# A graph attention layer with eight experts on eight cores: a new order of head and tail, and relus and the expert choice kept in PSUM banks

## The chip, the cores and the metric

The kernel runs on the 8 cores of one Trainium2 chip, one batch entry per core; the cores exchange nothing. The metric is device microseconds of the slowest core. Each core has TensorE (PE) for matmuls, VectorE (DVE), ScalarE (ACT) and GpSimd (POOL) for elementwise work, and SyncE (SP), which here issues nearly all transfers in the order in which they are written. Matmul results land in PSUM banks of 128 x 512 fp32 values; everything else lies in SBUF.

## The reference, cut to what matters

For each of 8 batch entries of 1024 tokens by 128 features:

```
xn  = layernorm(x)
q, k, v = xn Wq + bq, xn Wk + bk, xn Wv + bv          # 4 heads of 32
s   = clip(q k^T / sqrt(32), -10, 10), and -10 where adj == 0
ctx = softmax(s) v                                     # summed over 8 key blocks of 128
x1  = x + layernorm(ctx Wo + bo + xn) * gamma + beta
x2  = layernorm(x1)
g   = x2 Wg + bg + bias;  the two largest of 8 are kept, weights = softmax of those two
out = x1 + sum over experts e: weight_e * (relu(x2 W1_e + b1_e) W2_e + b2_e)
```

All experts are computed for all tokens; a token's weight is zero for the six that it did not choose. The hidden size of an expert is 256, two halves of 128.

## The kernel before, in words

The 1024 queries are two chunks of 512. For each chunk the 8 key blocks are taken in turn, which makes 16 **blocks** i. A block is: scores of four heads on PE (two pairs, `sc[0]` and `sc[1]`), two clips on DVE against a bound made from the adjacency (`make_bound`, two blocks at a time), two exponentials on ACT, sums and contexts on PE two blocks later, logarithm and reciprocal of the sums on ACT, and a normalisation on DVE three blocks later (`normalise`), whose result POOL adds up (`add_context`). There is no planner: the order of each engine is written out by hand, and semaphores join the engines.

Matmuls at full rate need operands split into an upper and a lower part. For scores, Q and K are laid as stacks of parts (`stack_q`, `stack_k`). The stacks of the first 512 tokens are made on PE (`turn_heads`) and copied out by ACT and DVE (`copy_stack`). Those of the second 512 tokens go through DRAM: `stack_end` on SP waits for the upper part (made by ACT, `upper_part`) and the lower part (DVE, `lower_part`), writes both, and loads them back in four pieces of 32 partitions. Blocks 4 to 7 need the end of stack_k, blocks 8 to 15 that of stack_q. The SP queue also carries x, eight adjacency loads of 512 KB, W1, and W2 in four pieces which overwrite W1's raw copy once POOL has split it (`weight_parts`).

Chunk 0's output projection, second norm and third norm run beside blocks 11 to 15. Then come `turn_x2` (transposes), `gates`, and `choose`, twelve small DVE steps that find each token's two experts, with one exponential on ACT between them (`exp_difference`); `turn_comb` and `spread_weight` bring the weights to all partitions, for experts 0 and 1 by a matmul into a bank, for the other six through DRAM (`spread_weights` on SP).

For each of 16 (chunk, expert) pairs n the stages are: `up` (six matmuls into `sc[n % 2]`), `relu` on ACT, `weighted` on DVE, `upper_hidden` on ACT, `lower_hidden` on POOL (its second half on DVE from n = 7), and `down` (six matmuls, added up over a chunk's experts in one bank). PE runs `up(n + 1)` and then `down(n - 2)`. Chunk 1's output projection stands behind `up(2)`, and its residual, norms, transposes, gates and choice are worked in between the experts of chunk 0. The relu (L765) writes an SBUF tensor, from which `weighted` (L1059) multiplies; the tensors of the choice, too, lie in SBUF, `before` in x2's place:

```
act.activation(act_r[n % 2][:, k, :], sc[n % 2][:, k, :], ACT.Relu, ...
dve.tensor_tensor(act_m[n % HIDS][:, k, :], act_r[n % 2][:, k, :], weight, ALU.mult)
```

`up(n)` waits until the relus of n - 2 have read the bank; `relu(n)` waits until both weightings of n - 2 are done.

## Time and profile before

| | us |
|---|---|
| median of 3 runs (range) | 155.8 (154.32 to 157.1) |
| profiled execution | 155.98 |
| its span on the slowest core, core 2 | 154.2 |
| spans of the 8 cores | 149.2 to 154.2 |
| busy on core 2: PE, DVE, ACT, POOL | 131.3, 125.5, 102.9, 85.8 |
| DMA moved | 14.29 MB |

A busy time is that of the instructions in the profiled execution on the slowest core; PE's counts pipelined matmuls with modelled ends. "L867" is line 867 of the kernel before. "out<-in" names what an instruction writes and reads; "x4" counts instructions. An entry in brackets is the idle time ahead of an instruction and what ended it.

### The profile page before, as it was taken

What the parts mean: (1) busy time and instruction counts of PE and PEld (TensorE: products, weight loads), DVE (VectorE), ACT (ScalarE), POOL (GpSimd) and SP (SyncE); (2) the same over time, 40 slices, a digit from 0 to 9 for tenths busy, and PEclk for the clock granted to TensorE, in tenths of its full rate; (3) what the DMA queues carried; (4) which work ended last, traced back from release to release, by engine and by line L of the source; (5) the groups of instructions that cost most, each with busy time, mean ns of one, the idle gap of its engine ahead of it and who ended that gap; (6) DMA issues with size and microseconds to landing.
All of it is one profiled execution on the core that took longest, in us unless ns stands there. A gap on an engine that the chain in (4) does not pass through costs nothing.

```text
span 154.2 us, 2131 instructions; the slowest of 8 cores (149.2 to 154.2 us)
## 1 busy us (share of the span) xinstructions
PE 131.3 (85%) x670; PEld 74.6 (48%) x670; DVE 125.5 (81%) x218; ACT 102.9 (67%) x166; POOL 85.8 (56%) x79
## 2 busy tenths in 40 slices
PE   5976899929999997996599969898978889999951
PEld 5954664222342332532112646465765557878640
DVE  1388899729599999999995582999999977999960
ACT  3125589944598896886488545779747699687711
POOL 7200999401775398935734242668996576636730
PEclk9999999975899999999959999999999999999985
DMA  4999313895999100000000000870000008600001
GB/s 89 225 288 333 141 60 134 187 245 201 215 210 348 47 0 0 2 0 0 4 0 0 0 2 9 166 242 0 0 2 0 0 25 206 254 0 0 2 0 68
DMA packets 6555, 14.29 MB, mean 93 GB/s; under 512 B 752, under 2 KB 1408, under 8 KB 6416
## 3 DMA queue, kind: packets, MB, share of 16 engines
q1 hardware_dynamic: 6256, 13.68, 30.9%
q10 hardware_dynamic: 288, 0.48, 1.9%
q8 instruction: 5, 0.08, 0.2%
q14 instruction: 6, 0.05, 0.1%
HBM read 12.55 MB, written 1.61 MB: 92 GB/s over the span
## 4 chain that ended last, share of the span: by engine, by line
PE 34%; DVE 23%; DMA 14%; issue 14%; POOL 7%; ACT 5%; SPq 2%; ACTq 0%; DVEq 0%; POOLq 0%
DVE clipped L867 7%; DMA adj<-in_adj 7%; PE scores L587 6%; POOL hid_lo L421 6%; PE pden L486 5%; DMA stack_k<-qk_parts 5%; PE pctx L496 5%; PE scores L476 4%; PE pden L623 3%; DVE weighted L1059 3%; DVE st L894 2%; DMA qk_parts<-k_hi 2%; PE pden L626 2%; DVE part_ctx L882 2%; ACT rden L701 1%
## 5 line engine op out<-in xcount | busy, mean ns | idle before, releaser
L421 POOL TENSOR_TENSOR hid_lo<-weighted,hid_hi 128x512 fp32r<-128x512 f32 x23 | 34.4, 1509 | 18.4 <-ACT hid_hi L773 18.4
L688 ACT ACTIVATE probs<-clipped 128x1024 f32<-128x1024 f32 x32 | 33.6, 1053 | 15.5 <-DVE clipped L867 15.4
L867 DVE SCALAR_TENSOR_TENSOR clipped<-scores,adj 128x1024 f32<-128x1024 f32 x32 | 37.7, 1213 | 6.3 <-PE scores L476 5.4
L339 POOL TENSOR_TENSOR ctxs<-ctxs,part_ctx 128x512 f32<-128x512 f32 x14 | 19.7, 1408 | 25.5 <-DVE part_ctx L882 25.3
L476 PE MATMUL scores<-stack_q,stack_k 128*128 128x512 f32 x64 | 22.5, 455 | 8.3 <-DVE clipped L867 4.6
L1059 DVE TENSOR_TENSOR weighted<-relu,spread 128x512 f32<-128x512 f32 x24 | 26.4, 1145 | 0.8 <-DMA spread<-comb_rows_dram 0.8
L773 ACT ACTIVATE hid_hi<-weighted 128x512 fp32r<-128x512 f32 x32 | 19.1, 632 | 6.8 <-DVE weighted L1059 6.6
L476 PEld LDWEIGHTS scores<-stack_q,stack_k 128*128 128x128 f32 x64 | 11.0, 201 | 24.3 <-DVE clipped L867 15.8
L765 ACT ACTIVATE relu<-scores,consts 128x512 f32<-128x512 f32 x32 | 20.2, 684 | 2.8 <-PE scores L587 2.8
L486 PE MATMUL pden<-probs,ones 128*32 128x512 f32 x128 | 18.8, 661 | 0.3 <-ACT lnden L695 0.3
L496 PE MATMUL pctx<-probs,v 128*32 128x512 f32 x128 | 18.4, 650 | 0.0
L587 PE MATMUL scores<-x_hi,w_hi 128*128 128x512 f32 x32 | 13.1, 409 | 0.0
L587 PE MATMUL scores<-x_lo,w_hi 128*128 128x512 f32 x32 | 12.7, 396 | 0.0
L587 PE MATMUL scores<-x_hi,w_lo 128*128 128x512 f32 x32 | 12.6, 395 | 0.0
L346 POOL TENSOR_TENSOR w_lo<-w_raw,w_hi 128x512 fp32r<-128x512 f32 x8 | 10.6, 1330 | 0.7
L882 DVE TENSOR_TENSOR part_ctx<-pctx,rden 128x512 f32<-128x512 f32 x14 | 9.5, 682 | 1.1 <-issue 1.1
L701 ACT ACTIVATE rden<-lnden 128x512 f32<-128x512 f32 x16 | 9.9, 620 | 0.1
L496 PEld LDWEIGHTS pctx<-probs,v 128*32 128x32 f32 x128 | 4.3, 118 | 11.3 <-issue 10.1
L695 ACT ACTIVATE lnden<-pden 128x512 f32<-128x512 f32 x16 | 9.3, 583 | 0.5 <-PE pden L486 0.5
L626 PE MATMUL pctx<-hid_lo,w_hi 128*128 128x512 f32 x16 | 6.7, 439 | 2.5 <-POOL hid_lo L421 2.5
L534 PE MATMUL misc<-ident 128*128 128x128 f32 x44 | 7.2, 340 | 1.6 <-POOL ident L367 1.6
L1067 DVE TENSOR_TENSOR hid_lo<-weighted,hid_hi 128x512 fp32r<-128x512 f32 x9 | 7.8, 875 | 0.2 <-ACT hid_hi L773 0.2
(160 smaller groups left out, 202.9 us busy)
## 6 DMA issues: line engine op xcount, KB each, us to landing
adj<-in_adj SPq DMA_DIRECT2D x8, 512.0 KB, 10.7
spread<-comb_rows_dram SPq DMA_DIRECT2D x12, 256.0 KB, 6.0
w_raw<-in_w SPq DMA_DIRECT2D x1, 1024.0 KB, 13.9
stack_k<-qk_parts SPq DMA_DIRECT2D x4, 256.0 KB, 4.6
w_raw<-in_w SPq DMA_DIRECT2D x4, 256.0 KB, 9.5
stack_q<-qk_parts SPq DMA_DIRECT2D x4, 256.0 KB, 4.7
xall<-in_x SPq DMA_DIRECT2D x2, 256.0 KB, 6.0
out_dram<-lnden SPq DMA_DIRECT2D x4, 128.0 KB, 3.4
```

The lines of the kernel that those rows point to most:

```text
L339: pool.tensor_tensor(ctxs[qc][:, :], ctxs[qc][:, :], part_ctx[g % 2][:, :], ALU.add).then_inc(s_add, 1)
L421: pool.tensor_tensor(hid[n % HIDS][1][:, k, :], act_m[n % HIDS][:, k, :], hid[n % HIDS][0][:, k, :].bitcast(F32), ALU.subtract).then_inc(( ...
L476: q = pe.matmul(sc[pair][:, i, :], stack[1][:, h, P * k:P * (k + 1)], stack[0][:, h, QC * qc:QC * (qc + 1)], start=True, stop=True)
L486: q = pe.matmul(pden[DH * h:DH * (h + 1), :], ones[:, :], probs[g % 3][:, h, :], start=True, stop=True)
L496: q = pe.matmul(pctx[g % 2][DH * h:DH * (h + 1), :], v[:, k, DH * h:DH * (h + 1)], probs[g % 3][:, h, :], start=True, stop=True)
L587: q = pe.matmul(sc[n % 2][:, k, :], w[:, e, cols], x[:, :], start=(at == 0), stop=(at == 2))
L688: act.activation(probs[g % 3][:, heads, :], clipped[g % 2][:, heads, :], ACT.Exp, scale=CLIP / HALF)\
L765: act.activation(act_r[n % 2][:, k, :], sc[n % 2][:, k, :], ACT.Relu, bias=b1[:, e * HC + k:e * HC + k + 1]).then_inc(s_relu, 1)
L773: act.activation(hid[n % HIDS][0][:, k, :], act_m[n % HIDS][:, k, :], ACT.Copy).then_inc(s_hh, 1)
L867: dve.scalar_tensor_tensor(out=clipped[g % 2][:, heads, :], in0=sc[pair][:, :, :], scalar=-HALF, in1=bound[:, qc, k, :].unsqueeze(1).to_br ...
L882: dve.tensor_tensor(out[:, :], pctx[g % 2][:, :], rden[g % 2][:, :], ALU.mult).then_inc(s_pc, 1)
L1059: dve.tensor_tensor(act_m[n % HIDS][:, k, :], act_r[n % 2][:, k, :], weight, ALU.mult)\
```

## The change

- **SP queue**: after the stack_k loads SP waits until they have landed before it issues anything else. W2 pieces 2 and 3 now stand between adjacency loads 5 and 6.
- **Head**: lower parts and stack copies go ahead of the adjacency bounds on DVE; only bound 0 is made before block 0. Block 0's scores go ahead of the last head turns and of K's second projection, which moves before the block loop into another bank, as does its eviction on ACT. Three warm-up matmuls fewer.
- **Tail of the attention**: `turn_x2(0)` and its copies one block earlier; the last block's sums and contexts move behind `gates(0)` and `up(0)`.
- **Relus in their bank**: for experts 2 to 7 of each chunk the relu is written back into its own bank of `sc`, and the weighting reads it there. `up(n + 2)` therefore waits, half by half, for the weightings of n.
- **Choice in a bank**: the logits are written twice, to SBUF and to the bank `misc`; `before`, `rank` and the masked values lie in that bank, so thirteen steps in place of twelve.
- **Second norm over four experts**: residual and statistics 2 behind expert 0's weightings, centring behind expert 1's, norm 2 and statistics 3 behind expert 2's, norm 3 behind expert 3's; x2's turn, gates and choice of chunk 1 come two experts later.

```diff
 TOP_K = 2
 HIDS = 3
...
 
 
...
+BOUND_AT = (0, 1, 2, 5, 7, 9, 10)
 LAG_PV, LAG_LN, LAG_INV, LAG_NORM = 2, 2, 2, 3
 
 
...
 
@@ -156,6 +154,9 @@
...
         def weight(n):
             return consts[:, C_W + n * D:C_W + (n + 1) * D]
@@ -228,6 +229,10 @@
         s_up, s_relu, s_cb, s_m, s_hh = (sem(f"s_{n}") for n in ("up", "relu", "weight_spread", "weighted", "hidden_upper"))
...
+            sp.wait_ge(s_stk, STACK_LOADS * 16)
...
             load_adj(4)
             load_w2(0)
             load_w2(1)
             stack_end(0, 4, s_stq)
-            for i in range(5, ADJ_LOADS):
-                load_adj(i)
+            load_adj(5)
             load_w2(2)
             load_w2(3)
+            for i in range(6, ADJ_LOADS):
+                load_adj(i)
...
-                if n == 3:
+                if n == 5:
                     lower_x2()
...
+            scores(0, 0)
             pe.wait_ge(s_Te, 2)
             pe.wait_ge(s_ob, 1)
             turn_heads(1, 1)
-            for i in range(G + LAG_PV):
+            project(1, 1, pctx[0])
+            scores(0, 1)
+            for i in range(1, G + LAG_PV):
...
-                if i == 0:
-                    project(1, 1, misc)
                 if i == 1:
                     project_v(0, pctx[1])
+                    pe.wait_ge(s_lo, 3)
                     project_v(1, pctx[0])
...
-                if i >= LAG_PV:
+                if LAG_PV <= i <= G:
                     sums(i - LAG_PV)
                     context(i - LAG_PV)
                 if i == 11:
                     out_project(0)
-                if i == 16:
+                if i == 15:
                     turn_x2(0)
...
-            def up(n):
...
-                if n >= 2:
+                if n >= 2 and n - 2 not in RELU_IN_PSUM:
                     pe.wait_ge(s_relu, HC * (n - 1))
...
-                for k in range(HC):
+                for k in halves:
+                    if n - 2 in RELU_IN_PSUM:
+                        pe.wait_ge(s_m, HC * (n - 2) + k + 1)
...
-                q.then_inc(s_up, 1)
+                if k == HC - 1:
+                    q.then_inc(s_up, 1)
...
             up(0)
+            sums(G - 1)
+            context(G - 1)
             up(1)
             turn_comb(0)
-            up(2)
+            up(2, (0,))
             for e in range(SPREAD_PE):
                 spread_weight(0, e)
+            up(2, (1,))
...
-                if n == 4:
-                    turn_x2(1)
-                if E <= n < E + SPREAD_PE:
-                    spread_weight(1, n - E)
+                if n == 6:
+                    gates(1)
+                if n == E:
+                    turn_comb(1)
+                if n == E + 1:
+                    spread_weight(1, 1)
                 if n >= 2:
                     down(n - 2)
-                if n == 4:
-                    gates(1)
-                if n == E - 1:
-                    turn_comb(1)
+                if n == 5:
+                    turn_x2(1)
+                if n == E:
+                    spread_weight(1, 0)
...
+            upper_part(1, 1, pctx[0], 3)
...
+                if i == 15:
+                    one_over_sums(i - LAG_INV)
                 if i < G:
                     exp(i, 1)
                 if i == 1:
                     copy_v(1, pctx[0], 5)
                 if i == 2:
                     upper_part(0, 1, misc, 6)
-                if i >= LAG_INV:
+                if i == 15:
+                    copy_x2(0)
+                elif i >= LAG_INV:
                     one_over_sums(i - LAG_INV)
-                if i == 16:
...
-                    act.activation(act_r[n % 2][:, k, :], sc[n % 2][:, k, :], ACT.Relu,
+                    act.activation(relu_of(n, k), sc[n % 2][:, k, :], ACT.Relu,
...
-                if n == 4:
+                if n == 6:
                     copy_x2(1)
+                if n == E:
+                    copy_comb(1)
                 upper_hidden(n - 1)
-                if n == E - 1:
...
-                if n == 2:
+                if n == 3:
                     rstd_of(mv3[:, :, :], rstd3[:, :], s_mv3, 2, s_eps3, s_r3)
+                if n == 7:
+                    exp_difference(1)
                 if n == 5:
-                    exp_difference(1)
-                if n == E - 2:
...
-                if i == 0:
+                if i < 2:
                     dve.wait_ge(s_g, c + 1)
                     dve.wait_ge(s_gb, 1)
-                    q = dve.tensor_tensor(logit[:, :, :], misc[:, 0:TC * E].rearrange("p (n e) -> p n e", n=TC),
+                    q = dve.tensor_tensor((logit[:, :, :], logit_bank)[i], misc[:, 0:TC * E].rearrange("p (n e) -> p n e", n=TC),
...
-                elif i == 1:
-                    q = dve.tensor_tensor(before, other, mine, ALU.subtract)
                 elif i == 2:
+                    q = dve.tensor_tensor(before, logit_bank.unsqueeze(2).to_broadcast(pairs),
+                                          logit[:, :, :].unsqueeze(3).to_broadcast(pairs), ALU.subtract)
...
                     dve.wait_ge(s_d2, c + 1)
-                    q = dve.scalar_tensor_tensor(out=chosen[:, :, :], in0=rank[:, :, :], scalar=float(TOP_K),
-                                                 in1=chosen[:, :, :], op0=ALU.is_lt, op1=ALU.mult)
-                elif i == 7:
-                    q = dve.tensor_reduce(top[:, 1, :], chosen[:, :, :], axis=AX.X, op=ALU.add)
+                    q = dve.scalar_tensor_tensor(out=kept, in0=rank, scalar=float(TOP_K), in1=chosen[:, :, :],
+                                                 op0=ALU.is_lt, op1=ALU.mult)
...
+            dve.wait_ge(s_consts, 16)
+            lower_part(0, 0, pctx[0], 1)
             make_bound(0)
-            make_bound(1)
-            dve.wait_ge(s_consts, 16)
+            lower_part(1, 0, sc[1][:, 0, :], 2)
+            copy_stack(0, 1)
+            copy_stack(1, 1)
             dve.wait_ge(s_rows, 16)
-            lower_part(0, 0, pctx[0], 1)
-            lower_part(1, 0, sc[1][:, 0, :], 2)
             output_bias()
-            for h in (1, 3):
-                for which in range(2):
-                    copy_stack(which, h)
+            copy_stack(0, 3)
+            copy_stack(1, 3)
...
-                if i == 1:
-                    lower_part(1, 1, misc, 3)
+                if i == 0:
+                    lower_part(1, 1, pctx[0], 3)
...
                 if i in BOUND_AT:
-                    make_bound(2 + BOUND_AT.index(i))
...
-                dve.tensor_tensor(act_m[n % HIDS][:, k, :], act_r[n % 2][:, k, :], weight, ALU.mult)\
+                dve.tensor_tensor(act_m[n % HIDS][:, k, :], relu_of(n, k), weight, ALU.mult)\
...
-            residual(1)
...
+                    residual(1)
                     stats2(1)
                 if n == 1:
                     centre(1)
+                if n == 2:
                     norm2()
                     stats3(1)
-                if n == 2:
+                if n == 3:
                     norm3(1)
-                if n == 4:
+                if n == 6:
                     for step in range(BEFORE_EXP):
                         choose(1, step)
```

## Rows read from the trace of the kernel before

**Rows 1.** Busy us by stage: length, PE, PEld, DVE, ACT, POOL, PEclk, DMA share, GB/s.

```profile
18.80:50.65 31.85, 28.00 (x154) 11.71 (x158) 25.85 (x28) 23.62 (x31) 17.92 (x17) 0.89 0.71 196
...
50.65:87.07 36.42, 31.81 (x209) 10.95 (x202) 32.84 (x55) 28.48 (x42) 22.33 (x20) 0.95 0.01 4
...
87.07:95.23 8.16, 6.64 (x33) 4.82 (x33) 4.70 (x14) 3.94 (x7) 2.58 (x2) 1.00 0.02 5
...
95.23:151.10 55.87, 50.04 (x204) 35.14 (x203) 51.54 (x82) 39.14 (x72) 35.87 (x24) 0.98 0.22 62
```

**Rows 2.** Chain of waits, 0 to 50 us: start us, length us, what.

```profile
2.11 11.10 DMA adj<-in_adj
...
18.80 1.23 DVE clipped L867
...
20.04 1.06 ACT probs L688
...
21.70 3.33 DMA qk_parts<-k_hi
...
26.37 7.24 DMA stack_k<-qk_parts
```

**Rows 3.** Landing of the stack_k loads (min/median/max), from the tile's view.

```profile
DMA to landing us min/median/max: 3.3/4.6/7.2
```

**Rows 4.** Timeline of DVE, 34 to 55 us: start us, us, instruction.

```profile
35.07 2.36 DVE L867 SCALAR_TENSOR_TENSOR clipped<-scores,adj 128x1024 f32<-128x1024 f32 x2 [3.09 <-PE scores L476]
...
50.65 2.34 DVE L867 SCALAR_TENSOR_TENSOR clipped<-scores,adj 128x1024 f32<-128x1024 f32 x2
...
53.52 2.34 DVE L867 SCALAR_TENSOR_TENSOR clipped<-scores,adj 128x1024 f32<-128x1024 f32 x2
```

**Rows 5.** Timeline of the SP queue, 37 to 42 us.

```profile
37.49 1.74 SPq L265 DMA_DIRECT2D stack_q<-qk_parts  x4
...
39.27 2.22 SPq L254 DMA_DIRECT2D adj<-in_adj  x3
```

**Rows 6.** DMA issues at 38.8 and at 39.3 us: count, size, us to landing.

```profile
stack_q<-qk_parts SPq DMA_DIRECT2D x1, 256.0 KB, 8.0
...
adj<-in_adj SPq DMA_DIRECT2D x1, 512.0 KB, 9.2
```

**Rows 7.** Timeline of PE, 84 to 95 us.

```profile
84.12 1.07 PE L486 MATMUL pden<-probs,ones 128*32 128x512 f32 x8
...
85.97 1.06 PE L522 MATMUL misc<-consts,x2s 128*128 128x8 f32 x8
...
94.06 1.16 PE L508 MATMUL pden<-consts,ctxs 128*128 128x128 f32 x8
```

**Rows 8.** Timelines of ACT and of DVE, 86 to 90 us.

```profile
86.12 0.63 ACT L701 ACTIVATE rden<-lnden 128x512 f32<-128x512 f32 x1
...
89.24 1.05 DVE L966 SCALAR_TENSOR_TENSOR chosen<-rank,chosen 128x32 f32<-128x32 f32 x1
```

**Rows 9.** Views of lines 1059 and 867: ns min/median/max, first and last start us.

```profile
L1059 DVE TENSOR_TENSOR weighted<-relu,spread x24: 676/730/1785, 103.0 to 144.9; 128x512 f32<-128x512 f32 x24
...
L1059 DVE TENSOR_TENSOR weighted<-relu,pctx x6: 652/680/689, 95.9 to 124.4; 128x512 f32<-128x512 f32 x6
...
L867 DVE SCALAR_TENSOR_TENSOR clipped<-scores,adj x32: 1192/1215/1226, 18.8 to 80.7; 128x1024 f32<-128x1024 f32 x32
```

**Rows 10.** Groups of instructions by form: count | busy us, mean ns | idle before.

```profile
L1059 DVE TENSOR_TENSOR weighted<-relu,spread 128x512 f32<-128x512 f32 x24 | 26.4, 1145 | 0.8 <-DMA spread<-comb_rows_dram 0.8
...
L765 ACT ACTIVATE relu<-scores,consts 128x512 f32<-128x512 f32 x32 | 20.2, 684 | 2.8 <-PE scores L587 2.8
...
L887 DVE TENSOR_TENSOR pden<-pden,xn 128x512 f32<-128x512 f32 x1 | 0.7, 700 | 3.2 <-PE pden L508 3.2
```

**Rows 11.** Timeline of PE, 138 to 141 us: first matmul of two consecutive experts.

```profile
138.07 0.40 PE L587 MATMUL scores<-x_hi,w_hi 128*128 128x512 f32 x1
...
140.87 0.40 PE L587 MATMUL scores<-x_hi,w_hi 128*128 128x512 f32 x1
```

More of the change, by code:

```diff
@@ L48 @@
 STACK_LOADS = 4
-WARM_UP = 22
+WARM_UP = 19
 TOP_K = 2
@@ L54 @@
 TINY = 1e-37
-BEFORE_EXP, AFTER_EXP, TOP_STEPS = 5, 6, 12
+BEFORE_EXP, TOP_STEPS = 6, 13
 LOWER_BY_DVE = tuple(range(E - 1, NQ * E))
 SPLIT_W2 = (5, 6, 11, 14)
-BOUND_AT = (2, 4, 6, 7, 9, 10)
+RELU_IN_PSUM = (*range(2, E), *range(E + 2, NQ * E))
+BOUND_AT = (0, 1, 2, 5, 7, 9, 10)
 LAG_PV, LAG_LN, LAG_INV, LAG_NORM = 2, 2, 2, 3
@@ L122, in build @@
         logit = sb("logit", [P, TC, E])
-        before = x2[:, 0:TC // 2, :].rearrange("p n (a e f) -> p (n a) e f", e=E, f=E)
-        rank = sb("rank", [P, TC, E])
         chosen = sb("chosen", [P, TC, E])
@@ L158, in build @@
         misc = ctx.enter_context(nc.psum_tensor("misc", [P, QC], F32))
+        logit_bank, rank, kept = (misc[:, TC * E * n:TC * E * (n + 1)].rearrange("p (n e) -> p n e", n=TC) for n in (1, 2, 3))
+        before = misc[:, TC * E * 4:TC * E * (4 + E)].rearrange("p (n e f) -> p n e f", e=E, f=E)
         def weight(n):
@@ L229, in build, with relu_of @@
         s_hl0, s_hl1, s_hl1d = (sem(f"s_hidden_lower{n}") for n in ("0", "1", "1_by_dve"))
+        def relu_of(n, k):
+            return (sc if n in RELU_IN_PSUM else act_r)[n % 2][:, k, :]
         def wait_lower(engine, n, k):
@@ L566, in _, with up @@
                     out_project(0)
-                if i == 16:
+                if i == 15:
                     turn_x2(0)
             gates(0)
-            def up(n):
+            def up(n, halves=range(HC)):
                 c, e = divmod(n, E)
@@ L740, in _ @@
                     exp(i, 0)
-                if i == 0:
-                    upper_part(1, 1, misc, 3)
                 if i == 1:
@@ L958, in choose @@
                     dve.wait_ge(s_ties, 2)
                     q = dve.tensor_tensor(before, before, ties[:, :, :].unsqueeze(1).to_broadcast(pairs), ALU.is_gt)
-                elif i == 4:
-                    q = dve.tensor_tensor(chosen[:, :, :], logit[:, :, :], per_expert(top[:, 0, :]), ALU.subtract)
                 elif i == 5:
-                    q = dve.tensor_reduce(rank[:, :, :], before, axis=AX.X, op=ALU.add)
+                    q = dve.tensor_tensor(chosen[:, :, :], logit_bank, per_expert(top[:, 0, :]), ALU.subtract)
@@ L964, in choose @@
                 elif i == 6:
+                    q = dve.tensor_reduce(rank, before, axis=AX.X, op=ALU.add)
+                elif i == 7:
                     dve.wait_ge(s_d2, c + 1)
-                    q = dve.scalar_tensor_tensor(out=chosen[:, :, :], in0=rank[:, :, :], scalar=float(TOP_K),
-                                                 in1=chosen[:, :, :], op0=ALU.is_lt, op1=ALU.mult)
-                elif i == 7:
-                    q = dve.tensor_reduce(top[:, 1, :], chosen[:, :, :], axis=AX.X, op=ALU.add)
+                    q = dve.scalar_tensor_tensor(out=kept, in0=rank, scalar=float(TOP_K), in1=chosen[:, :, :],
+                                                 op0=ALU.is_lt, op1=ALU.mult)
@@ L970, in choose @@
                 elif i == 8:
+                    q = dve.tensor_reduce(top[:, 1, :], kept, axis=AX.X, op=ALU.add)
+                elif i == 9:
                     q = dve.reciprocal(top[:, 1, :], top[:, 1, :])
-                elif i == 9:
+                elif i == 10:
                     dve.wait_ge(s_zero, 1)
@@ L975, in choose @@
                         dve.wait_ge(s_cTT, 1)
-                    q = dve.tensor_tensor(comb, chosen[:, :, :], per_expert(top[:, 1, :]), ALU.mult)
-                elif i == 10:
+                    q = dve.tensor_tensor(comb, kept, per_expert(top[:, 1, :]), ALU.mult)
+                elif i == 11:
                     q = dve.tensor_scalar(comb2[:, :, 0:E].bitcast(F32R), comb, 1.0, None, ALU.mult)
@@ L1024, in _ @@
                 if i in BOUND_AT:
-                    make_bound(2 + BOUND_AT.index(i))
+                    make_bound(1 + BOUND_AT.index(i))
                 if i == 12:
```

11 lines of the change are left out of this document (4 added, 7 removed).

## The prediction

> **What bounds the kernel now.** I read busy time by stage first: it has to be seen that no engine is the bound everywhere. I cut the span at the first clip (18.8), at the first clip of score block 8 (50.65), where the gate logits are ready (87.07), at the end of the second output projection (95.23) and at the last matmul (151.1). From 18.8 to 50.65 no engine is full, the DMA share is 0.71 and the granted clock has fallen to 0.89 [rows 1]: this stage waits for transfers. From 50.65 to 87.07 DVE is busy 32.84 of 36.42 us. In the expert stage, 95.23 to 151.1, DVE is busy 51.54 of 55.87 us, with PE at 50.04 [rows 1]. Then the chain of waits: before the first clip a landing of the adjacency, then a clip and an exponential ahead of K's upper part, its way through DRAM, and the last stack_k load, 7.24 us long, landing at 33.61 [rows 2]; a load takes 3.3 to 7.2 us [rows 3]. The clip of block 4 starts at 35.07 after 3.09 us idle [rows 4]. Next in line come the Q loads (issued from 37.49, the last one 8.0 us to landing, so about 46.8) and adjacency load 5 (39.27 + 9.2 = 48.5) [rows 5, 6].
>
> **The change, part by part.**
>
> *Head and stack_k.* K's second half is projected and evicted before block 0's first exponential: clip and exponential, 1.23 + 1.06 = 2.3 us, no longer stand ahead of it, and the lower parts don't queue behind adjacency load 1 any more [rows 2]. I take both K writes as 2.5 us earlier; at the same durations stack_k is complete at 33.6 - 2.5 = 31.1, about when block 4 wants it (its clip sat idle from 32.0 [rows 4]). Alone on the queue the last load lies between 3.3 and 7.2 us; I take the median 4.6 [rows 3]: 26.4 - 2.5 + 4.6 = 28.5. The 3.1 us stall goes: block 4 at 32.0.
>
> What is late next: SP stands in a wait until 28.5, and adjacency 4, W2 pieces 0 and 1, the Q writes and the Q loads are queued behind it. The five transfers up to the Q writes are 1.57 MB (512, 256, 256, 256 and 256 KB); at the stage's 196 GB/s [rows 1] 8.0 us, so the Q writes land at about 35.2 and 36.5 and the Q loads start about 1.6 us earlier than 37.49 [rows 5]. Adjacency 5 follows at 48.5 - 1.6 = 46.9 [rows 6]; with its conversion (some 0.6 us) block 8 starts at 47.5 instead of 50.65 [rows 4]: **-3.1 us**. Without this floor block 8 could start four blocks of 2.87 us [rows 4] after 32.0, at 43.5, or -7.1; with Q late by as much as SP now waits, it would be -1.2 (worked out below). POOL's second-weight pieces come before adjacency 6 and 7, which are wanted two blocks later; I cost that order at nothing, covered by those blocks. The first clip hardly moves: the last head turn stands ahead of it in both orders. The order of bound conversions moves one 0.7 us piece of DVE from ahead of the first clip into each of the first blocks: within the same DVE queue, nothing. PE's new wait for K's lower part, ahead of V's second projection, has block 1's scores in front of it, which wait longer, for block 0's clips: nothing.
>
> By the Trainium skill (DMA: Bandwidth & Descriptors, "Queues, rings and completion order") descriptors on one DMA engine are consumed in ring order. By that, loads queued behind stack_k take nothing from it, and the new SP wait would only delay what follows; it is rival 1.
>
> *Second norm's tail and gates.* The x2 transposes and gates move ahead of the last sums and contexts: one pair, 85.97 - 84.12 = 1.85 us, leaves their path [rows 7]. Given back: the exponential of the choice stands on ACT behind the last logarithm and reciprocal, which now wait for sums that run after the first up-projection. Gates end at 87.03 - 1.85 = 85.2; six matmuls of 0.233 us (2.80 us for twelve [rows 11]) 1.4; sums 0.9; ACT twice 0.63 [rows 8] and an exponential of 0.2: the masking step at 89.0. It started at 89.24 and took 1.05 us for 32 columns [rows 8], which I read as blocked; in a bank I take 0.2. It ends at 89.2 instead of 90.3: **-1.1 us** for the choice, and for the output projection behind it, which starts at 94.06 now [rows 7]. Unblocking nothing gives -0.2; a free exponential -1.85.
>
> *Experts.* The weighting with both operands in SBUF runs 676 to 1785 ns, mean 1145; with one operand in PSUM 652 to 689 [rows 9, 10]. The clip, also one PSUM and one SBUF tensor, spreads from 1192 to 1226 only, through all of POOL's work [rows 9]. So the excess comes from two SBUF tensors beside POOL, and a relu left in its bank saves 24 x (1.145 - 0.680) = 11.2 us of DVE. 51.5 - 11.2 = 40.3 us: DVE is no longer the bound. The choice in a bank takes off more, uncounted.
>
> By the Trainium skill (VectorE: DVE Perf Modes, the TRN2 errata table) a PSUM source has a fixed term of 120 cycles against 58 from SBUF. By that alone each weighting would be 62 cycles (65 ns at its 0.96 GHz) dearer, 1.6 us over 24 instead of 11.2 saved, and the time 153.4, in rival 4. The minima, 652 and 676 [rows 9], show no such surcharge.
>
> Not shown is ScalarE writing into a bank. Nearest: VectorE adding in place in a bank, 700 ns for 512 columns [rows 10]. From 0.58 to twice the relu's 0.684 I take 0.684. At twice, 24 x 0.684 = 16.4 us bring ACT's 39.14 [rows 1] to 55.5: the stage would save nothing.
>
> What then bounds is PE. After the output projection it owes 13 up- and 16 down-projections of six matmuls: 174 x 0.233 = 40.6 us; transposes, biases, gates, choice and spreads are some 5.5 more by estimate, 46.1, under the 50.04 busy [rows 1], which counts overlaps and a slow end. Today it loses 55.87 - 46.1 = 9.8 us to waits. Left or new: an up-projection now waits for the weighting two experts back, which stands on DVE behind residual, statistics, norm and centring for experts 1 to 3; those lumps are shorter after spreading over four experts but start the chain. I take 4 us of waits, between 1 and 9.8: stage 50.1, **-5.8 us**. The moved gates, turns and second choice keep their matmul count. Three warm-up matmuls fewer: nothing, since the first turn waits for the first norm; in-bank logits add one copy of 0.2 us, included above.
>
> **Sum.** The profiled execution is 155.98 us, 0.2 above the median 155.8, so the two are the same. 155.98 - 3.1 - 1.1 - 5.8 = **146.0 us**.
>
> **Rivals.**
> 1. *The queue pays the gain back.* Stack_k lands at 31.1 in spite of being alone and SP's wait shifts Q: 31.1 + 8.0 = 39.1 for the second Q write, 37.8 for the first; Q loads 0.3 later, block 8 at 49.4, -1.2. Time 147.9. For: the loads share one destination pattern, and the stage moves just 196 GB/s [rows 1]. Against: the later three took up to twice the first [rows 3].
> 2. *PE waits for DVE's lumps.* Waits of 8 instead of 4 us: 150.0. For: up-projections 4 to 6 now depend on DVE. Against: DVE has some 10 us to spare.
> 3. *Slower: the lower clock.* If every up-projection of the first chunk waits, the granted clock falls to its 1.2 GHz level as after the stack_k stall (0.89 over that stage [rows 1]). An expert at that level costs 2.80 us more [rows 11]. Gains of 10.0 are gone after 3.6 experts and +2% reached at 4.7; with six experts it is 146.0 + 16.8 = 162.8. Against: the last experts ran beside a DVE just as late at 2.80 each [rows 11].
> 4. *The weighting gets no cheaper.* If DVE is held with one SBUF tensor too, or a bank costs as much as it saves, the expert stage keeps its 55.87: 155.98 - 3.1 - 1.1 = 151.8; with 1.6 us more, 153.4. For: DVE's share of that stage is the largest in the kernel. Against: the clip's spread and the two minima [rows 9].
>
> **Numbers.** Forecast 0.62, rivals 0.15, 0.15, 0.04, 0.04 in this order. The range takes in the forecast's bounds (without the DMA floor and with 1 us of waits: 139.0 at the extreme, which I cut to 141) and rivals 1 and 2: 141 to 151. About 2%, 3.1 us, is what can be told from no change: 152.7 and 158.9. Faster holds forecast, rivals 1 and 2 but for a tail of 0.02: 0.90; within 2%: that tail and rival 4: 0.06; slower: 0.04.
>
> **What would show it.** Right: no wait for stack_k; block 8's clip at 47 to 48 behind adjacency 5 or Q; weightings all near 0.68 us; PE the fullest engine of the expert stage with 2.8 us an expert. Wrong: a relu clearly over 0.7 us, up-projections waiting for weightings by more than 4 us in total, a granted clock under 0.9 in the expert stage, or block 8 after 49.

## The result and the profile after

The changed kernel takes 145.4 us (median of 4 runs, 145.1 to 146.0), the kernel before 155.3 in the same comparison: a ratio of 0.939, interval 0.932 to 0.946. The forecast was 146.0. The profiled execution took 145.12 us; its longest core is core 1, with a span of 143.3 us. In the kernel before it was core 2. Some executions of every version are slower on one die; the ratios leave them out, and of e8 only such an execution was profiled.

Busy time of core 1, cut as in [rows 1] but for one cut less: at the first clip, at block 8's first clip, at the end of the second output projection and at the last matmul (length, PE, PEld, DVE, ACT, POOL, clock, DMA share, GB/s):

```profile
18.54:47.15 28.61, 25.77 (x161) 10.53 (x164) 27.24 (x30) 24.21 (x32) 19.37 (x18) 1.00 0.67 190
47.15:90.81 43.66, 36.65 (x233) 15.13 (x226) 38.53 (x71) 32.23 (x49) 24.73 (x23) 1.00 0.06 22
90.81:140.26 49.45, 46.95 (x205) 35.08 (x203) 37.70 (x81) 37.91 (x71) 31.16 (x24) 1.00 0.26 70
```

The three stages were 31.85, 44.58 (36.42 + 8.16) and 55.87 us on core 2 before [rows 1]. They are 3.2, 0.9 and 6.4 us shorter. In the first stage the clock is whole, where it was at 0.89. In the expert stage PE, at 46.95 us, is now the fullest engine, and DVE has fallen from 51.54 to 37.70.

The timeline of DVE on core 1 answers [rows 4]. Block 4's clips (32.96) start with no idle time ahead of them; adjacency load 5 holds DVE for 1.03 us, and block 8 starts at 47.15. The line at 85.66 is the masking step of [rows 8], the three from 109.12 are steps of the second choice, the last one is two lower halves at the end; they are read further down:

```profile
32.96 2.34 DVE L885 SCALAR_TENSOR_TENSOR clipped<-scores,adj 128x1024 f32<-128x1024 f32 x2
...
46.54 0.69 DVE L873 TENSOR_SCALAR adj<-adj 128x1024 f32<-128x1024 int32 x1 [1.03 <-DMA adj<-in_adj]
47.15 2.35 DVE L885 SCALAR_TENSOR_TENSOR clipped<-scores,adj 128x1024 f32<-128x1024 f32 x2
...
85.66 0.20 DVE L984 SCALAR_TENSOR_TENSOR misc<-misc,chosen 128x32 f32<-128x32 f32 x1 [1.62 <-ACT chosen L731]
...
109.12 0.43 DVE L971 TENSOR_TENSOR misc<-misc,logit 128x256 f32<-128x256 f32 x1
...
109.58 0.43 DVE L977 TENSOR_TENSOR misc<-misc,ties 128x256 f32<-128x256 f32 x1
109.92 0.18 DVE L979 TENSOR_TENSOR chosen<-misc,top 128x32 f32<-128x32 f32 x1
...
136.62 3.08 DVE L1085 TENSOR_TENSOR hid_lo<-weighted,hid_hi 128x512 fp32r<-128x512 f32 x2 [0.16 <-ACT hid_hi L791]
```

SyncE's queue answers [rows 5]. K's upper part is written from 19.50 (21.70 before [rows 2]), the wait for stack_k ends at 29.35, and the Q loads are issued at 36.76, 0.7 us earlier than before:

```profile
19.50 0.33 SPq L265 DMA_DIRECT2D qk_parts<-k_hi  x1
...
21.55 1.75 SPq L270 DMA_DIRECT2D stack_k<-qk_parts  x4
29.35 0.35 SPq L259 DMA_DIRECT2D adj<-in_adj  x1
...
36.76 1.74 SPq L270 DMA_DIRECT2D stack_q<-qk_parts  x4
```

The views of the weighting and of the lower halves (ns min/median/max) answer [rows 9]: 24 weightings by a loaded spread, which ran from 676 to 1785 ns, lie between 659 and 691. The lower halves (the subtractions that make the lower part of the hidden values), which stayed on two SBUF tensors, still spread:

```profile
L1077 DVE TENSOR_TENSOR weighted<-scores,spread x24: 659/678/691, 95.9 to 135.8; 128x512 f32<-128x512 f32 x24
L428 POOL TENSOR_TENSOR hid_lo<-weighted,hid_hi x23: 1269/1297/1746, 90.8 to 137.4; 128x512 fp32r<-128x512 f32 x23
L1085 DVE TENSOR_TENSOR hid_lo<-weighted,hid_hi x9: 680/1359/1775, 118.1 to 137.9; 128x512 fp32r<-128x512 f32 x9
```

Relus into a bank, by form (count | busy us, mean ns), cost no more than into SBUF [rows 10]:

```profile
L783 ACT ACTIVATE scores<-scores,consts 128x512 f32<-128x512 f32 x24 | 14.9, 661 | 3.1 <-PE scores L598 3.1
...
L783 ACT ACTIVATE relu<-scores,consts 128x512 f32<-128x512 f32 x8 | 5.0, 682 | 0.9 <-PE scores L598 0.8
```

And the waits of PE in the expert stage (us in total, times, longest) name the weighting for 2.3 us:

```profile
PE scores L598 <- DVE weighted L1077: 2.3, 2, 1.7
```

**All eight cores.** The kernel's time is that of the longest core, but a step is better judged on all of them. From the timelines of one execution each I took the lengths of four stages in us, a clip taken at its start: median of the eight cores (shortest to longest).

| kernel | first clip to block 8's | to the last clip | to the end of the second output projection | to the last matmul |
|---|---|---|---|---|
| before | 29.2 (27.9-31.9) | 31.5 (29.9-33.2) | 15.2 (14.6-16.1) | 54.1 (53.7-55.9) |
| changed | 28.0 (27.5-28.8) | 29.0 (28.9-29.6) | 14.1 (14.1-14.1) | 48.4 (48.3-49.5) |
| e1 | 30.1 (28.6-32.1) | 33.0 (29.4-34.8) | 14.6 (14.6-16.0) | 57.0 (56.9-57.0) |
| e2 | 28.3 (27.5-30.4) | 29.7 (28.9-32.6) | 14.1 (14.1-14.1) | 55.2 (54.6-58.8) |
| e3 | 28.6 (27.5-30.4) | 29.5 (28.9-30.2) | 14.1 (14.1-14.1) | 51.8 (51.7-52.8) |
| e9 | 28.3 (27.5-30.7) | 29.0 (28.9-29.8) | 14.1 (14.1-14.1) | 53.2 (52.5-53.7) |
| e10 | 27.9 (27.5-30.0) | 29.1 (28.9-29.6) | 14.1 (14.1-14.1) | 49.9 (49.9-51.1) |
| e5 | 28.5 (28.1-29.7) | 28.9 (28.9-29.9) | 14.1 (14.1-14.1) | 48.5 (48.3-49.4) |
| e6 | 31.1 (28.5-32.5) | 30.0 (28.9-31.1) | 14.1 (14.1-14.1) | 48.3 (48.3-50.1) |
| e7 | 29.3 (27.5-31.6) | 31.4 (30.9-33.3) | 14.1 (14.1-14.1) | 48.4 (48.3-49.9) |
| e8 | 29.0 (27.5-30.9) | 29.5 (28.9-30.1) | 14.6 (13.9-15.5) | 48.4 (48.3-48.9) |
| e11 | 28.5 (27.5-30.3) | 29.2 (28.9-29.6) | 14.1 (14.1-14.1) | 47.8 (47.8-48.6) |
| e12 | 28.6 (27.3-30.3) | 30.4 (30.4-30.9) | 14.1 (14.1-14.1) | 48.4 (48.3-50.3) |
| e13 | 28.2 (27.5-29.2) | 28.9 (28.9-29.8) | 14.1 (14.1-14.1) | 47.8 (47.8-48.4) |

On the median core the change saves 1.2, 2.6, 1.1 and 5.7 us. The second number was not in my sum at all.

### The profile page after: what moved, and what is told of

Same layout as the page of the kernel before. It is cut to its first block, busy times and chain, and to the rows that moved or that the text cites. A ratio compares the mean times of both kernels' runs of the same rounds, so it can differ in the third digit from the quotient of the medians.

```text
span 143.3 us, 2124 instructions; the slowest of 8 cores (139.2 to 143.3 us)
## 1 busy us (share of the span) xinstructions
PE 124.6 (87%) x664; PEld 72.5 (51%) x664; DVE 113.3 (79%) x220; ACT 102.0 (71%) x166; POOL 81.2 (57%) x79
## 4 chain that ended last, share of the span: by engine, by line
PE 39%; DVE 24%; issue 14%; ACT 10%; DMA 9%; DVEq 2%; ACTq 0%
DVE clipped L885 12%; PE scores L598 11%; DMA spread<-comb_rows_dram 4%; DMA xall<-in_x 4%; PE pden L493 4%; PE scores L483 3%; PE pctx L635 3%; ACT rden L718 3%; PE pden L635 3%; PE pctx L503 2%; DVE st L912 2%; PE pden L638 2%; PE pctx L638 2%; DVEq L78 1%; PE scores L463 1%
## 5 line engine op out<-in xcount | busy, mean ns | idle before, releaser
L428 POOL TENSOR_TENSOR hid_lo<-weighted,hid_hi 128x512 fp32r<-128x512 f32 x23 | 30.0, 1324 | 17.7 <-ACT hid_hi L791 17.7
L483 PE MATMUL scores<-stack_q,stack_k 128*128 128x512 f32 x64 | 21.4, 433 | 7.4 <-DVE clipped L885 7.1
L483 PEld LDWEIGHTS scores<-stack_q,stack_k 128*128 128x128 f32 x64 | 10.1, 188 | 23.4 <-DVE clipped L885 18.9
L1077 DVE TENSOR_TENSOR weighted<-scores,spread 128x512 f32<-128x512 f32 x24 | 15.2, 679 | 4.2 <-ACT scores L783 3.5
L783 ACT ACTIVATE scores<-scores,consts 128x512 f32<-128x512 f32 x24 | 14.9, 661 | 3.1 <-PE scores L598 3.1
L493 PE MATMUL pden<-probs,ones 128*32 128x512 f32 x128 | 17.0, 604 | 0.0
L503 PE MATMUL pctx<-probs,v 128*32 128x512 f32 x128 | 16.7, 593 | 0.0
L1085 DVE TENSOR_TENSOR hid_lo<-weighted,hid_hi 128x512 fp32r<-128x512 f32 x9 | 10.4, 1159 | 0.5 <-ACT hid_hi L791 0.5
L598 PEld LDWEIGHTS scores<-x_hi,w_hi 128*128 128x128 f32 x32 | 6.0, 188 | 5.9 <-DVE weighted L1077 3.5
L873 DVE TENSOR_SCALAR adj<-adj 128x1024 f32<-128x1024 int32 x8 | 7.8, 969 | 1.0 <-DMA adj<-in_adj 1.0
```

The costliest lines, as they stand in the source:

```text
L428: pool.tensor_tensor(hid[n % HIDS][1][:, k, :], act_m[n % HIDS][:, k, :], hid[n % HIDS][0][:, k, :].bitcast(F32), ALU.subtract).then_inc(( ...
L483: q = pe.matmul(sc[pair][:, i, :], stack[1][:, h, P * k:P * (k + 1)], stack[0][:, h, QC * qc:QC * (qc + 1)], start=True, stop=True)
L493: q = pe.matmul(pden[DH * h:DH * (h + 1), :], ones[:, :], probs[g % 3][:, h, :], start=True, stop=True)
L503: q = pe.matmul(pctx[g % 2][DH * h:DH * (h + 1), :], v[:, k, DH * h:DH * (h + 1)], probs[g % 3][:, h, :], start=True, stop=True)
L598: q = pe.matmul(sc[n % 2][:, k, :], w[:, e, cols], x[:, :], start=(at == 0), stop=(at == 2))
L783: act.activation(relu_of(n, k), sc[n % 2][:, k, :], ACT.Relu, bias=b1[:, e * HC + k:e * HC + k + 1]).then_inc(s_relu, 1)
```

## The experiments

My theory for the expert stage: a DVE operation on two SBUF tensors is held up by POOL, one that reads a bank is not, and DVE set the stage. The rival: the gain comes from the order of norm and choice. For the head: the start of K and the empty queue, against the floor of the transfers behind. The kernel before took 156.8 to 157.0 us in these comparisons, 155.3 in the first, so kernels of different comparisons are set side by side by their ratio to it.

**e1: the relus alone.** The kernel before, plus:

```
+RELU_IN_PSUM = (*range(2, E), *range(E + 2, NQ * E))
-act.activation(act_r[n % 2][:, k, :], sc[n % 2][:, k, :], ACT.Relu, ...
+act.activation(relu_of(n, k), sc[n % 2][:, k, :], ACT.Relu, ...
+if n - 2 in RELU_IN_PSUM: pe.wait_ge(s_m, HC * (n - 2) + k + 1)      # in up(n)
```

> The kernel before, with the relus of experts 2 to 7 of either chunk written back into their PSUM bank and nothing else of the change. Theory A (the weighting's price beside POOL made the expert stage): the 24 weightings by a loaded spread run at 0.66 to 0.70 us each instead of 1.145, about 11 us of VectorE go, the stage from the second output projection to the last matmul falls from 53.7 to 55.9 us (by core) to 49 to 51, the run to 149 to 152 us. Rival B (the place of the relus helps only with the new order of the norm, since the up-projection two experts on now waits for a weighting that stands behind the whole norm): TensorE waits for weightings by 4 us or more, the run is at 153 to 156.

160.4 us, ratio 1.022 (1.010 to 1.033): slower than the kernel before. The weightings are cheap (24 with a mean of 680 ns), yet the stage is 57.0 us on every core. The timeline of PE on core 0 shows two waits for a weighting; the second of them comes with the second choice:

```profile
106.93 0.51 PE L594 MATMUL scores<-x_hi,w_hi 128*128 128x512 f32 x1 [3.35 <-DVE weighted L1066]
...
120.70 0.50 PE L594 MATMUL scores<-x_hi,w_hi 128*128 128x512 f32 x1 [1.56 <-DVE weighted L1066]
```

On DVE the weighting at 106.22 stands behind the norm of the second half:

```profile
101.50 1.25 DVE L1066 TENSOR_TENSOR weighted<-relu,pctx 128x512 f32<-128x512 f32 x2
102.67 1.13 DVE L913 SCALAR_TENSOR_TENSOR pden<-pden,mv,rows 128x128 f32<-128x128 f32 x4
103.83 1.13 DVE L924 SCALAR_TENSOR_TENSOR pden<-pden,rstd,xall 128x128 f32<-128x128 f32 x4
105.00 0.89 DVE L901 BATCH_NORM_STATS2 st<-pden 128x6 f32<-128x128 f32 x4
105.92 0.38 DVE L905 BATCH_NORM_AGGREGATE mv<-st 128x2 f32<-128x6 f32 x4
106.22 1.26 DVE L1066 TENSOR_TENSOR weighted<-scores,spread 128x512 f32<-128x512 f32 x2
```

After the first wait the clock falls (length, PE, PEld, DVE, ACT, POOL, clock):

```profile
107.00:109.00 2.00, 2.00 (x6) 1.59 (x7) 2.00 (x6) 1.14 (x2) 1.38 (x2) 0.62 0.00 0
109.00:111.00 2.00, 2.00 (x6) 1.52 (x6) 1.70 (x4) 1.24 (x2) 1.14 (x1) 0.53 0.00 0
111.00:113.00 2.00, 2.00 (x11) 1.60 (x10) 0.54 (x1) 0.00 (x0) 0.00 (x0) 1.00 0.00 0
```

A clock of 0.53 is close to the lower of its two levels, 1.2 of 2.4 GHz. Rival B holds, and more strongly than I had written it: the bank moves the release of PE's bank from the relu to the weighting, and whatever stands ahead of the weighting on DVE becomes PE's wait.

**e2: the rest without the relus.** The changed kernel with `RELU_IN_PSUM = ()`.

> The changed kernel with every relu back in SBUF, all else as changed. Theory A: weightings spread again from 0.68 to 1.8 us with a mean of 1.05 to 1.15, VectorE is the fullest engine of the expert stage again, the stage goes from 48.3 to 49.4 us back to 52 to 55, the run from 145.4 to 149 to 151. Rival B (order, choice and load order brought the stage's gain): the stage stays under 50.5 and the run within 1.5 us of 145.4.

155.0 us, ratio 0.987 (0.977 to 0.997). The stage is 55.2 us. The view of the weightings on core 0, min/median/max:

```profile
L1077 DVE TENSOR_TENSOR weighted<-relu,spread x24: 657/1503/1787, 96.3 to 142.7; 128x512 f32<-128x512 f32 x24
```

The mean by core is 1.06 to 1.27 us. Theory A, and beyond its range: the whole expert-stage gain goes without the bank (55.2 against 54.1 before).

**e3: relus in SBUF, POOL idle.** As e2, with

```
+LOWER_BY_DVE = tuple(range(NQ * E))
-lower_hidden(n, 0)                                   # on POOL
+for k in range(HC): dve.tensor_tensor(...)           # both halves on DVE
```

> As e2, with the lower halves of the hidden values all subtracted on VectorE (both halves of all 16 experts), so that POOL does next to nothing in the expert stage. Theory A (a weighting with two SBUF sources is slow only beside POOL): all 24 run at 0.66 to 0.72 us, like those with a PSUM source; VectorE's lower halves also at 0.68, where those of the changed kernel took 0.68 to 1.78. The run's time says little: VectorE takes on 23 halves, some 15 to 16 us, 51 us in all, 147 to 151 us. Rival B (two SBUF sources are dear in themselves, or SBUF is slowed by the other engines too): a mean of 1.0 us or more stays.

150.3 us, ratio 0.959 (0.951 to 0.968). POOL has one subtraction left in the stage. Both kinds of operation on two SBUF tensors, on core 2, min/median/max:

```profile
L1083 DVE TENSOR_TENSOR hid_lo<-weighted,hid_hi x32: 681/685/694, 95.6 to 143.4; 128x512 fp32r<-128x512 f32 x32
L1074 DVE TENSOR_TENSOR weighted<-relu,spread x24: 661/684/693, 97.9 to 140.9; 128x512 f32<-128x512 f32 x24
```

This settles the mechanism: with POOL out of the way 24 weightings on two SBUF tensors take 661 to 693 ns, as those from a bank. It also shows that a DVE with 23 more halves of work, but unhindered, beats e2: 51.8 us for the stage against 55.2.

**e9: the bank without the new norm order.** The changed kernel with

```
+residual(1)                  # ahead of the loop over the experts
 if n == 1: centre(1); norm2(); stats3(1)
 if n == 2: norm3(1)          # and ScalarE's rstd one expert earlier
```

> The changed kernel with the second norm where it stood: the residual ahead of the first weighting, the rest of the norm behind the second, the last scaling behind the third. Relus stay in their bank. Theory A (bank and order need each other: an up-projection waits for the weighting two experts back, and the weightings of experts 1 and 2 stand behind the lumps): TensorE waits for weightings by 4 to 7 us in the first experts, its clock falls for some us after that, the expert stage goes from 48.3 to 49.4 us to 51 to 56, the run to 148 to 153. Rival B (what made e1 slow was something else of the old kernel): stage under 50.5, run within 1.5 of 145.4.

151.3 us, ratio 0.966 (0.959 to 0.974); the stage is 53.2 us, 4.8 longer than in the changed kernel. PE on core 0, and the clock in windows around:

```profile
96.78 0.70 PE L598 MATMUL scores<-x_hi,w_hi 128*128 128x512 f32 x1 [3.34 <-DVE weighted L1077]
```

```profile
94.00:96.00 2.00, 0.00 (x0) 0.00 (x0) 1.93 (x12) 1.31 (x3) 2.00 (x2) 1.00 0.57 152
96.00:98.00 2.00, 1.23 (x3) 1.04 (x4) 2.00 (x8) 1.74 (x4) 0.77 (x2) 0.73 0.00 1
98.00:100.00 2.00, 2.00 (x6) 1.54 (x6) 1.79 (x4) 0.36 (x1) 1.97 (x2) 0.50 0.00 0
```

The wait of e1 is back, 3.34 us, and with it the lower clock. Theory A: with the bank but without the spread norm the stage is only 0.9 us under that of the kernel before. The changed kernel without both, bank and spread norm, was not run. The rest of e1's loss against e9 (57.0 to 53.2) I did not take apart; the old second choice, with its wait of 1.56 us, is in it.

**e10: the choice's arrays in SBUF.** Tensors of their own for `logit_bank`, `rank`, `kept` and `before`.

> The changed kernel with the choice's four arrays in SBUF tensors of their own instead of in a bank. Theory A: the steps that meet POOL's work get slow again (up to 1.0 to 1.3 us for 32 columns), in the first choice one or two of them, so 0.5 to 1.5 us later at the second output projection, in the second choice hidden, since VectorE is not the bound there: 145.9 to 147.0. Rival B (POOL is idle during the first choice, the bank brings nothing): 145.4 within 0.4.

147.9 us, ratio 0.943 (0.938 to 0.948), which alone is not to be told from the changed kernel; the stages tell more. (e4 was the same edit and gave no result.) Theory A missed the place: the way through the first choice is unchanged (14.1 us), since POOL's one addition beside it (80.82 to 82.10 on core 0) is over when the masking step starts at 82.70. The second choice, which I had called hidden, makes the stage 1.6 us longer on the median core, and the shortest of e10, 49.9, is longer than the longest of the changed kernel. Three steps of it, on core 0:

```profile
105.27 1.33 DVE L971 TENSOR_TENSOR before<-choice,logit 128x256 f32<-128x256 f32 x1
...
106.63 1.40 DVE L977 TENSOR_TENSOR before<-before,ties 128x256 f32<-128x256 f32 x1
107.95 1.27 DVE L979 TENSOR_TENSOR chosen<-choice,top 128x32 f32<-128x32 f32 x1
```

1.33, 1.40 and 1.27 us, against 0.43, 0.43 and 0.18 in the changed kernel's timeline above: 3.0 us of DVE, of which 1.6 reach the end.

**e5: no wait for stack_k.** Minus `sp.wait_ge(s_stk, STACK_LOADS * 16)`.

> The changed kernel without SyncE's wait for the stack_k loads, so that adjacency load 4 and two weight pieces are issued right behind them. Theory A (the loads need the queue to themselves): the last stack_k load takes up to 7 us instead of 4.8, block 4's first clip, 14.4 us after block 0's in the changed kernel, comes 0.5 to 2 us later on several cores; 145.5 to 147.5. Rival B (what stands behind a load on the queue takes nothing from it, the wait only delays the rest): block 4 as before, adjacency load 5 up to 1.5 us earlier, 144.3 to 145.4.

145.6 us, ratio 0.931 (0.919 to 0.944): not to be told from the changed kernel. Landing of the stack_k loads on core 0, in e5 and in the changed kernel:

```profile
DMA to landing us min/median/max: 3.7/4.6/7.3
```

```profile
DMA to landing us min/median/max: 3.1/4.6/5.6
```

The longest load is 1.7 us longer with traffic behind it (7.3 against 5.6; by core 6.5 to 7.6 against 5.2 to 6.5), so part of each theory is there. Loads behind do take something, against what the prediction drew for its rival 1, but block 4 waits for stack_k on no core. On four cores it starts 1.1 us late (15.5 against 14.4); theirs are the cores whose granted clock falls to 0.50 at 21 to 22 us. Why it falls there stays open. In return no core waits for adjacency load 5, which in the changed kernel holds four of them by 0.3 to 1.2 us. In the end neither is seen.

**e6: K's second half where it was**, behind block 0's scores and first exponential.

> The changed kernel with K's second half where it was: projected behind both pairs of block 0's scores, its upper part behind the first exponential, its lower part behind block 1's first clip. Theory A (the 2.3 us head start of K is what ended the wait of block 4 and brings Q and adjacency 5 forward): K writes 2 to 2.5 us later, block 4's clip 0.5 to 2 us later, block 8's clip 1 to 2.5 us later than in the changed kernel; 146.4 to 148. Rival B (the queue alone did it, or adjacency load 5 sets block 8 whatever K does): within 0.6 of 145.4.

149.4 us, ratio 0.957 (0.945 to 0.968). Block 4 does not wait (14.6 us after block 0 on all cores, 14.4 in the changed kernel). What is late is the queue: adjacency load 5, here on core 2 of e6, the worst of eight:

```profile
49.50 0.69 DVE L874 TENSOR_SCALAR adj<-adj 128x1024 f32<-128x1024 int32 x1 [5.13 <-DMA adj<-in_adj]
```

Theory A in its second half only, and beyond its range: beside the new wait of SyncE, K's head start is worth 3.1 us to block 8 on the median core, because everything behind stack_k on SyncE's queue moves with it, not because block 4 waits. That is more than the change gained there. The kernel before, with the late K and no wait, reaches block 8 after 29.2 us, e6 after 31.1. This points to SyncE's wait as what makes a late K dear, but the changed kernel with the late K and without the wait was not run.

**e7: second-weight pieces 2 and 3 last**, behind adjacency loads 5 to 7 as before.

> The changed kernel with the second-weight pieces 2 and 3 behind adjacency loads 5 to 7, as before the change. Theory A (POOL stands in the wait for piece 2 and the context additions behind it are late): VectorE's normalisation waits 0.8 to 1.6 us for a context addition around 50 to 54 us on most cores, as on cores 0, 1 and 3 before, and where the clock then falls another 1.6 us; the way from block 8's first clip to the last clip grows from 28.9 us to 30 to 33; 146 to 148.5. Rival B (the forecast's zero for this order): within 0.5 of 145.4.

150.2 us, ratio 0.961 (0.947 to 0.974). From block 8 to the last clip 31.4 us instead of 29.0, the time of the kernel before. On core 1, POOL first (it stands 8.50 us in the wait for the piece, the context addition behind it), then DVE, then the clock from 60 to 64 us:

```profile
51.98 0.62 POOL L350 TENSOR_SCALAR w_hi<-w_raw 128x512 fp32r<-128x512 f32 x1 [8.50 <-DMA w_raw<-in_w]
...
53.93 1.29 POOL L345 TENSOR_TENSOR ctxs<-ctxs,part_ctx 128x512 f32<-128x512 f32 x1
```

```profile
55.36 0.69 DVE L899 TENSOR_TENSOR part_ctx<-pctx,rden 128x512 f32<-128x512 f32 x1 [1.19 <-POOL ctxs L345]
...
65.61 2.36 DVE L884 SCALAR_TENSOR_TENSOR clipped<-scores,adj 128x1024 f32<-128x1024 f32 x2 [1.56 <-PE scores L482]
```

```profile
60.00:64.00 4.00, 3.96 (x19) 1.17 (x20) 4.00 (x5) 3.54 (x6) 3.53 (x5) 0.64 0.01 2
```

Theory A. A normalisation waits 1.19 us for the addition, PE stands, and at a clock of 0.64 the scores are another 1.56 us late. A normalisation waits so on all eight cores (0.80 to 1.65 us). The trace of the kernel before has the same wait, here on its core 1:

```profile
53.30 0.69 DVE L882 TENSOR_TENSOR part_ctx<-pctx,rden 128x512 f32<-128x512 f32 x1 [1.56 <-POOL ctxs L339]
```

**e8: the last sums ahead of the gates.**

> The changed kernel with the last sums and contexts ahead of the x2 transposes' gates again. Theory A (the masking step moved by only 0.4 us against the last clip, and the wrong way, since ScalarE's logarithm now waits for sums behind an up-projection): gates some 1.9 us later after the last clip, masking step 0.2 to 0.6 us earlier, end of the second output projection within 0.6; 145.0 to 146.2. Rival B (the forecast's step): the second output projection 1.1 to 1.85 us later, 146.5 to 147.3.

147.2 us, ratio 0.942 (0.929 to 0.956): not to be told from the changed kernel. I read only a pattern that the trace of the kernel before has too: from the last clip to the second output projection, four cores take 13.9 us and four some 15.5 (before: 14.6 and some 16.1 on four each). The first four are as Theory A has it, the others as Rival B. The longer ones, here core 1, have a clock of 0.50 after a wait of 1.98 us:

```profile
78.84 1.06 PE L493 MATMUL pden<-probs,ones 128*32 128x512 f32 x8 [1.98 <-ACT lnden L710]
```

```profile
80.00:82.00 2.00, 2.00 (x9) 0.34 (x10) 0.69 (x1) 1.97 (x4) 1.48 (x2) 0.50 0.00 0
```

But core 5, one of the shorter four, has the same wait at the same place and keeps its clock:

```profile
78.10 1.06 PE L493 MATMUL pden<-probs,ones 128*32 128x512 f32 x8 [1.98 <-ACT lnden L710]
```

```profile
80.00:82.00 2.00, 2.00 (x20) 0.85 (x20) 0.69 (x1) 1.97 (x5) 1.49 (x2) 1.00 0.00 0
```

So the moved sums bring nothing by themselves (13.9 against 14.1). They fill a gap, and in the changed kernel no fall of the clock begins in this stage on any core. That the gap is the cause is argued, not shown: it was followed by a fall on some cores only.

**e11: the end from a bank.** In the changed kernel

```
+WEIGHTED_IN_PSUM = ((NQ * E - 2, 1), (NQ * E - 1, 0), (NQ * E - 1, 1))
-dve.tensor_tensor(act_m[n % HIDS][:, k, :], relu_of(n, k), weight, ALU.mult)
+dve.tensor_tensor(weighted_of(n, k), relu_of(n, k), weight, ALU.mult)
```

and both lower halves of expert 15 on DVE.

> An improvement that follows if POOL is what slows VectorE's operations on two SBUF tensors: in the changed kernel the last two weightings are written into the bank of their relu as well (second half of expert 14, both halves of expert 15), and VectorE subtracts both lower halves of expert 15 from there. Theory A: these lower halves take 0.68 us instead of 1.54 each, the last matmul ends 0.8 to 1.5 us earlier, 144.0 to 144.7. Rival B (the end hangs on ScalarE's upper halves or on POOL): 145.0 to 145.8.

145.7 us, ratio 0.927 (0.921 to 0.932). The last lower halves on DVE, on core 0:

```profile
137.63 0.69 DVE L1095 TENSOR_TENSOR hid_lo<-scores,hid_hi 128x512 fp32r<-128x512 f32 x1
138.60 1.29 DVE L1095 TENSOR_TENSOR hid_lo<-scores,hid_hi 128x512 fp32r<-128x512 f32 x2 [0.28 <-ACT hid_hi L800]
```

Two took 3.08 us in the changed kernel (the last line of its timeline above), now one takes 0.69 and two take 1.29. The stage is 0.5 us shorter on the median core; I had put 0.8 to 1.5, so Theory A holds in the mechanism and not in the size. The last expert now ends without a wait of PE, so its matmuls set the end.

**e12: three adjacency conversions on POOL.**

```
+pool.tensor_scalar(bound[...], adj[...], 0, HALF, ALU.is_gt, ALU.subtract)    # loads 3, 6, 7
```

> A second improvement by the same rule: three of the eight adjacency conversions (loads 3, 6 and 7, written as greater than zero, the same for entries of 0 and 1) go from VectorE to POOL, since the clips and normalisations beside them read a bank. Theory A: VectorE, 32.7 of 34.0 us busy from block 8's clip to the gates, loses 2.0 us there and 1.1 us before; clips stay at 1.19 to 1.23 us; load 5 takes back part of the first; 142.8 to 144.2. Rival B (POOL's conversions make its context additions late, so that normalisations wait): 145 to 147.

147.9 us, ratio 0.942 (0.937 to 0.947): no gain over the changed kernel (0.932 to 0.946), and from block 8 to the last clip 30.4 us instead of 29.0. One conversion takes POOL 3.6 us (min/median/max in ns) where DVE needs 0.68 to 1.46, and a clip waits for it, 2.83 to 2.85 us on every core, here on core 0:

```profile
L414 POOL TENSOR_SCALAR adj<-adj x3: 3617/3623/3652, 28.7 to 59.1; 128x1024 f32<-128x1024 int32 x3
```

```profile
59.17 2.36 DVE L901 SCALAR_TENSOR_TENSOR clipped<-scores,adj 128x1024 f32<-128x1024 f32 x2 [2.84 <-POOL adj L414]
```

The rival, though it is a clip that waits, not a normalisation.

**e13: e11 and e5 together.**

> The changed kernel with the two edits that looked free or better put together: the last weightings and lower halves in a bank (e11, 0.5 us off the expert stage on every core) and no wait of SyncE for stack_k (e5, no core waited for adjacency load 5, which held the two longest cores of e11 for 2.4 to 2.7 us). Theory A: expert stage 47.8 us, block 8's first clip 27.5 to 29.5 us after block 0's on all cores, ratio to the kernel before 0.915 to 0.927, some 1 us under the changed kernel. Rival B (without the wait stack_k or the clock costs as much as adjacency 5 gains): ratio 0.927 to 0.94, no difference to the changed kernel or to e11.

144.3 us, ratio 0.920 (0.914 to 0.926). It has the lowest ratio of all versions: its interval lies under that of the changed kernel, which was measured in another comparison, and overlaps that of e11. The parts are as expected, 47.8 us for the stage and 27.5 to 29.2 us to block 8 on all cores.

## Why the prediction was right where it was, and where not

- **Head, -3.1 us: right for the longest core, partly by errors that cancel.** On core 1 K's write was issued at 19.50, the loads landed by 29.35 (forecast 28.5), load 5 let DVE go at 46.54 (46.9), block 8 started at 47.15 (47.5). The last stack_k load took 6.5 us alone on the queue where I had taken 4.6, so the Q loads start 0.7 us earlier and not 1.6; load 5 then landed 8.0 us after its issue instead of 9.2. "Alone on the queue" gained nothing that is seen in the end (e5). And -3.1 belongs to the worst core of each kernel; on the core that I worked from, core 2, block 8 came 4.4 us earlier after the first clip. On the median core it is -1.2, since on five of eight block 4 had waited only 0.6 to 1.0 us before.
- **Order of the second weights, "I cost that order at nothing, covered by those blocks": this step failed.** I named adjacency 6 and 7 as what could be late, and looked at core 2, whose late block 8 had hidden it. What the order moves is POOL's wait with context additions behind it: 2.4 us from block 8 to the last clip (e7), 2.6 on the median core between before and changed.
- **Second norm's tail, -1.1 us: mis-sized, and met by the median core by luck.** On core 2, from which I worked, the way from the last clip to the end of the output projection fell by 0.5 us. The masking step is at 85.66 us, 8.9 after the last clip where it was 8.6: the six matmuls ahead of the sums took 1.9 us (81.18 to 83.11), not 1.4. So the exponential took back more than the gates gained, and without the step's fall from 1.05 to 0.20 us nothing would be left. That fall comes from the order, not from the bank (e10). The four cores that had kept their clock in this stage gain 0.5 us, the four whose clock had fallen 2.0; the median of 1.1 lies between two cases that I had not seen.
- **Experts, -5.8 us: right, in size and mechanism.** Weightings 0.679 us (forecast 0.680), relus into a bank 0.661 (0.684), PE the bound at 2.72 us an expert (up-projections start at 127.28, 130.00 and 132.72), waits 2.3 us by name (4 taken). The stage fell by 6.4 us on the longest core, 5.7 on the median. What the working did not say is that the term is not the bank's own: alone it costs 2.9 us (e1, 57.0 against 54.1), and rivals 2 and 3, waits on DVE's lumps and a lower clock, are what then happens. I had priced both only for the full change, where the waits stay at 2.3 us and the clock does not fall in this stage.
- **Second choice in a bank, "uncounted":** 1.6 us (e10). They are part of the 5.7; without them the stage is 49.9 us, where the forecast had 50.1.
- **Rivals.** 1: the queue neither paid back nor earned (e5). 4: excluded by the weightings of the changed kernel, 659 to 691 ns beside a POOL at work, and by e1.

By the Trainium skill (SBUF — State Buffer, "Who interferes with whom") a VectorE instruction with two SBUF inputs contends with a GpSimd instruction that reads SBUF, and one with at most one SBUF input, outside the two-port modes, does not. Weightings of 657 to 1787 ns in e2, 661 to 693 in e3 and 659 to 691 in the changed kernel agree with it.

By the Trainium skill (VectorE: DVE Perf Modes, "The TRN2 errata — SBUF-src ops pay a fixed extra latency per instruction") a PSUM source has the larger fixed term. Medians of 678 ns from a bank and 684 from SBUF (e3) show no such surcharge here, so the measurement decides.

The sum was 146.0 and the result 145.4 partly by luck: a head term taken from the worst core stood in for an order that I had priced at nothing, and the tail's term was twice what core 2 gave.

## What to carry to other kernels

Before moving an operand into a bank, ask who waits for that bank: the release moves from the reader to the reader's reader, and all that stands ahead of it on that engine becomes a wait (e1, e9). Two edits that each lengthen a stage alone (by 2.9 us the bank in e1, by 1.1 the rest in e2) can shorten it by 5.7 together, so price them jointly and undo them singly. Read a stage on all cores, not only on the longest: a wait hidden there can set the time of another.
